# Scatters on four semaphores, zero fill in rows of 1792 bytes, merged one-hots and selections, and loads of an edge pass ahead of the store of sums

## The edit

The scatters count on four semaphores in turn, and each waits until the one four before it has landed; the other waits on scatters follow this. GpSimd no longer waits for the counts to be made before it goes on. The zero fill writes rows of 448 f32 (1792 bytes) instead of 64 (256 bytes). The two one-hots of a chunk lie side by side and are made by one VectorE operation instead of two; the rows of slots lie in chunk order in DRAM, so that a chunk of an edge pass takes one transfer and one comparison instead of two. In the edge passes SyncE loads windows 0 and 1 first, and then stores the sums of window w-2 among the loads of window w, after the fifth chunk. A semaphore that nobody waited for is gone.

```diff
 FT = WT // FCH
+LIVE = 4
+PUTS = WT // LIVE
 CH = 7
...
 CHUNKS_R = -(-NB // RB)
+ZW = 448
+PAIR = 2 * CH
 EPS = 1e-5
...
         mark = sb("mark", [1, 8])
-        zero = sb("zero", [P, H + 1])
+        zero = sb("zero", [P, ZW])
...
         psplit0 = carve(0, NB * 3 * (D + 1), bf16)
-        ohs_c = [carve(19 + 1.75 * c, CH * P, bf16) for c in range(NC)]
-        oht_c = [carve(31.25 + 1.75 * c, CH * P, bf16) for c in range(NC)]
+        hot_c = [carve(19 + 3.5 * c, PAIR * P, bf16) for c in range(NC)]
+        ohs_c = [hot[:, 0:CH * P] for hot in hot_c]
+        oht_c = [hot[:, CH * P:PAIR * P] for hot in hot_c]
         ctw = [carve(43.5 + 12.25 * i, NB * P, bf16) for i in range(2)]
...
         qtab = carve(98, NB * H)
-        selS = [carve(73.5 + 1.75 * c, CH * P, bf16) for c in range(NC)]
-        selT = [carve(85.75 + 1.75 * c, CH * P, bf16) for c in range(NC)]
+        sel_c = [carve(73.5 + 3.5 * c, PAIR * P, bf16) for c in range(NC)]
+        selS = [sel[:, 0:CH * P] for sel in sel_c]
+        selT = [sel[:, CH * P:PAIR * P] for sel in sel_c]
         sumT = [carve(98 + 1.75 * c, CH * P, bf16) for c in range(NC)]
...
         fwin_in = [sem(f"fwin_in{i}") for i in range(2)]
-        feat_put = [sem(f"feat_put{i}") for i in range(2)]
+        feat_put = [sem(f"feat_put{i}") for i in range(LIVE)]
         placed_ready = sem("placed_ready")
...
         gate_made = sem("gate_made")
-        msg_made = sem("msg_made")
         msg_hi = sem("msg_hi")
...
             for i in range(NC):
-                z = feat_slot[i * (FROWS // NC):(i + 1) * (FROWS // NC), :].rearrange("(p r) f -> p r f", p=P)
-                sp.dma_start(z, zero[:, 0:D].rearrange("p (a f) -> p a f", a=1).to_broadcast((P, FROWS // NC // P, D)))\
+                rows = FROWS // NC * D // P // ZW
+                z = feat_slot[i * (FROWS // NC):(i + 1) * (FROWS // NC), :].rearrange("(p r a) f -> p r (a f)", p=P, r=rows)
+                sp.dma_start(z, zero[:, :].rearrange("p (a f) -> p a f", a=1).to_broadcast((P, rows, ZW)))\
                     .then_inc(filled[int(i > 0)], 16)
...
-                def load(w):
-                    if k == 4:
-                        for h in range(2):
-                            sp.wait_ge(feat_put[h], w * (FCH // 2 * FT * 16) + FCH // 2 * FT * 16)
+                def load(w, between=None):
                     for c in range(NC):
-                        if not isinstance(w, int):
+                        if not isinstance(w, int) or w > 0:
                             sp.wait_ge(pre_made, w * NC + (m * GB + c + 1 - NC))
-                        for kk, to in ((0, selS[c]), (1, selT[c])):
-                            row = slot_rows[bass.ds(w, 1), kk * NB + c * CH:kk * NB + (c + 1) * CH, :]
-                            sp.dma_start(to, row.rearrange("a k s -> a (k s)").to_broadcast((P, CH * P))).then_inc(slot_in[c], 16)
+                        rows = slot_rows[bass.ds(w, 1), c * PAIR:(c + 1) * PAIR, :]
+                        sp.dma_start(sel_c[c], rows.rearrange("a k s -> a (k s)").to_broadcast((P, PAIR * P))).then_inc(slot_in[c], 16)
                         if k == 4:
+                            if c == 0:
+                                for i in range(LIVE):
+                                    sp.wait_ge(feat_put[i], w * (PUTS * 16) + PUTS * 16)
                             fs = feat_slot.rearrange("(w p b) f -> w p (b f)", w=NB, p=P)
...
                                 .then_inc(slot_in[c], 16)
+                        if between is not None and c == 4:
+                            store(between)
...
                 load(0)
-                with sp.Fori(1, NB) as w:
-                    load(w)
-                    store(w - 1)
+                load(1)
+                with sp.Fori(2, NB) as w:
+                    load(w, w - 2)
+                store(NB - 2)
                 store(NB - 1)
...
+            def puts_before(i, n):
+
+                return (n - i + LIVE - 1) // LIVE
+
             def fetch(w, c):
...
                 if not isinstance(w, int) or w > 0 or c >= 2:
-                    pool.wait_ge(feat_put[h], w * (FCH // 2 * FT * 16) + c // 2 * FT * 16)
+                    for i in range(LIVE):
+                        pool.wait_ge(feat_put[i], w * (PUTS * 16) + puts_before(i, (c - 1) * FT) * 16)
                 pool.dma_start(fwin[h].rearrange("p (t f) -> p t f", t=FT),
...
                 if not isinstance(w, int) or w >= 2:
-                    for h in range(2):
-                        pool.wait_ge(feat_put[h], w * (FCH // 2 * FT * 16) - FCH // 2 * FT * 16)
+                    for i in range(LIVE):
+                        pool.wait_ge(feat_put[i], w * (PUTS * 16) - PUTS * 16)
                 pool.dma_start(sidx_p[odd][:, :], sidx_w[:, bass.ds(w * WT, WT)]).then_inc(sidx_kept, 16)
...
                         n = c * FT + t
+                        i = n % LIVE
+                        if not isinstance(w, int) or w > 0 or n >= LIVE:
+                            pool.wait_ge(feat_put[i], w * (PUTS * 16) + n // LIVE * 16)
+                            pool.nop(nofuse=True)
                         pool.indirect_dma_start(
...
                             fwin[h][:, t * D:(t + 1) * D], None, bounds_check=FROWS - 1, oob_is_err=False)\
-                            .then_inc(feat_put[h], 16)
-                        if t == 2 and c < FCH - 1:
+                            .then_inc(feat_put[i], 16)
+                        if t == 4 and c < FCH - 1:
                             fetch(w, c + 1)
-                        if t == 2 and c == FCH - 1 and more:
+                        if t == 4 and c == FCH - 1 and more:
                             fetch(w + 1, 0)
-                        if t == 5 and c == FCH - 1 and more:
+                        if t == 6 and c == FCH - 1 and more:
                             fetch_rows(w + 1, 1 - odd)
...
             pool.wait_ge(filled[1], 16 * (NC - 1))
-            with pool.Fori(3, 5) as i:
-                put_features(i * 2, 0)
-                put_features(i * 2 + 1, 1)
-            pool.wait_ge(cs_made, NB * NC)
-            with pool.Fori(5, NB // 2) as i:
+            with pool.Fori(3, NB // 2) as i:
                 put_features(i * 2, 0)
...
                     at = 2048 + (c + odd) % 2 * 512
-                    pe.wait_ge(slot_in[c], 48 * w + 48)
+                    pe.wait_ge(slot_in[c], 32 * w + 32)
                     if later(w, c, 2):
...
                         act.wait_ge(rows_made, w)
-                    o = PS[:, 3072:3072 + 2 * NB4].rearrange("p (k b) -> p k b", k=2)[:, :, 0:NB]
-                    nc.scalar.activation(sd1[:, 0:2 * NB].rearrange("p (k b) -> p k b", k=2), o, ACT.Copy)
-                    nc.scalar.activation(SD[:, bass.ds(w * (2 * NB), 2 * NB)].rearrange("p (k b) -> p k b", k=2), o, ACT.Copy)\
+                    o = PS[:, 3072:3072 + 2 * NB4].rearrange("p (k b) -> p k b", k=2)[:, :, 0:NB].rearrange("p k (c j) -> p k c j", c=NC)
+                    nc.scalar.activation(sd1[:, 0:2 * NB].rearrange("p (c k j) -> p k c j", c=NC, k=2), o, ACT.Copy)
+                    nc.scalar.activation(SD[:, bass.ds(w * (2 * NB), 2 * NB)].rearrange("p (c k j) -> p k c j", c=NC, k=2), o, ACT.Copy)\
                         .then_inc(sd_kept, 1)
...
                     if k == 4:
-                        nc.scalar.activation(hid[i], PS[:, at:at + CH * P], ACT.Relu).then_inc(msg_made, 1)
+                        nc.scalar.activation(hid[i], PS[:, at:at + CH * P], ACT.Relu)
                         nc.scalar.activation(parts3[i][:, 0:n], PS[:, at:at + CH * P], ACT.Relu).then_inc(pre_free, 1)
...
                         dve.wait_ge(sd4_made, w + 1)
-                    for k, to in ((0, ohs_c[c]), (1, oht_c[c])):
-                        at = (k * NB + c * CH) * 4
-                        last = V.tensor_tensor(
-                            to.rearrange("p (b s a) -> p b s a", b=CH, a=4),
-                            sd4[odd][:, at:at + CH * 4].rearrange("p (b s a) -> p b s a", s=1, a=4).to_broadcast((P, CH, P // 4, 4)),
-                            iota1[:, :].rearrange("p (b s a) -> p b s a", b=1, a=4).to_broadcast((P, CH, P // 4, 4)), ALU.is_equal)
-                    last.then_inc(hot_made, 1)
+                    V.tensor_tensor(
+                        hot_c[c].rearrange("p (b s a) -> p b s a", b=PAIR, a=4),
+                        sd4[odd][:, c * PAIR * 4:(c + 1) * PAIR * 4].rearrange("p (b s a) -> p b s a", s=1, a=4)
+                        .to_broadcast((P, PAIR, P // 4, 4)),
+                        iota1[:, :].rearrange("p (b s a) -> p b s a", b=1, a=4).to_broadcast((P, PAIR, P // 4, 4)), ALU.is_equal)\
+                        .then_inc(hot_made, 1)
...
-                    dve.wait_ge(slot_in[c], 48 * w + 48 if k == 4 else 32 * w + (48 * NB + 32))
-                    V.tensor_scalar(selS[c], selS[c], pnum1[:, 0:1], None, ALU.is_equal)
```

(9 more changed lines are left out.)

## What the kernel has to compute

```python
edge_index = jnp.stack([src, dst])
x = _layernorm(x + _L0(x, edge_index))              # hypergraph convolution, twice
x = _layernorm(x + _L1(x, edge_attr_64, src, dst))  # edge network
x = _layernorm(x + _L2(x, edge_index))              # gated messages
x = _layernorm(x + _L3(x, edge_index))              # normalised sum over neighbours

# _L1: edge network
edge_in = jnp.concatenate([edges, nodes[receivers], nodes[senders]], axis=-1)
h = jax.nn.relu(edge_in @ We1 + be1)
new_edges = h @ We2 + be2
agg = segment_sum(new_edges, receivers)
# _L2: gated messages
gate = jax.nn.sigmoid(k[dst] + q[src])
agg = segment_sum(gate * v[src], dst)
```

## Baseline

| what | value |
| --- | --- |
| timed, median of 3 runs | 5509.07 us (5475.67 to 5522.33) |
| span of the profiled execution | 7358.4 us |
| PE (TensorE) busy | 4866.3 us, 66% |
| DVE (VectorE) busy | 3454.7 us, 47% |
| ACT (ScalarE) busy | 2501.9 us, 34% |
| POOL (GpSimd) busy | 2368.3 us, 32% |
| DMA | 1103.68 MB, mean 150 GB/s |
| 1764 scatters (L753) | 1855.7 us busy on POOL, mean 1052 ns |

### Profiler output for the unedited kernel

The page is one execution under the profiler, slowest core; times in us unless marked ns, Lnnn a source line. Parts: engine busy times, 40 slices in busy tenths (PEclk is TensorE's granted clock), DMA queues, the critical chain, the costliest instruction groups (busy, mean ns, idle before and its releaser), DMA issues.

```text
span 7358.4 us, 157880 instructions
## 1 busy us (share of the span) xinstructions
PE 4866.3 (66%) x61948; PEld 4161.5 (57%) x61948; DVE 3454.7 (47%) x5668; ACT 2501.9 (34%) x3821; POOL 2368.3 (32%) x2387
## 2 busy tenths in 40 slices
PE   2773599623332223328959999999999758877857
PEld 2662488511220112117948888878878657777757
DVE  7992488200000000001046666666666468888842
ACT  1332499200000000000035555555555345555520
POOL 0787400577777777771000000000000013333310
PEclk9666799755555555558979999999999779999989
DMA  7963477722332222327933343443433144444457
GB/s 150 222 140 103 165 290 287 236 74 89 108 111 75 81 88 93 110 88 312 389 123 118 125 132 116 129 129 114 135 122 121 46 157 144 141 144 148 150 193 306
DMA packets 802722, 1103.68 MB, mean 150 GB/s; under 512 B 428155, under 2 KB 708081, under 8 KB 794988
## 3 DMA queue, kind: packets, MB, share of 16 engines
q1 hardware_dynamic: 721658, 986.29, 41.0%
q0 software_dynamic: 73696, 111.71, 5.3%
q10 hardware_dynamic: 7056, 0.91, 0.1%
HBM read 788.30 MB, written 314.35 MB: 150 GB/s over the span
## 4 chain that ended last, share of the span: by engine, by line
PE 35%; issue 26%; another core or an unknown queue 13%; DVE 9%; ACT 5%; DMA 5%; POOL 4%; SPq 2%; DVEq 0%; POOLq 0%; ACTq 0%
PE PS L1052 8%; POOL arena L685 4%; PE PS L1137 4%; PE PS L1141 4%; PE PS L1161 4%; PE PS L1089 4%; PE PS L1148 4%; DMA arena<-feat_slot 3%; PE PS L988 2%; PE PS L1120 2%; DVE arena L1726 1%; ACT arena L1343 1%; PE PS L827 1%; ACT arena L1347 1%
## 5 line engine op out<-in xcount | busy, mean ns | idle before, releaser
L753 POOL DMA_INDIRECT feat_slot<-SK,sidx_p x1764 | 1855.7, 1052 | 1060.5 <-issue 1039.8
L1137 PE MATMUL PS<-arena 128*128 128x128 bf16 x14406 | 1471.6, 222 | 271.6 <-DVE arena L1965 269.2
L1052 PE MATMUL PS<-arena 128*128 128x192 bf16 (+1 forms) x7203 | 832.8, 266 | 1028.1 <-issue 908.2
L1141 PE MATMUL PS<-arena 128*128 (+2 forms) x14406 | 1437.7, 209 | 1.9
L685 POOL TENSOR_TENSOR arena<-arena 128x448 bf16<-128x448 f32 x343 | 360.6, 1051 | 3349.2 <-ACT arena L1443 3349.2
L1052 PEld LDWEIGHTS PS<-arena 128*128 128x128 bf16 x7203 | 648.4, 103 | 1213.5 <-issue 1099.1
L1137 PEld LDWEIGHTS PS<-arena 128*128 128x128 bf16 x14406 | 976.9, 99 | 348.9 <-issue 170.6
L1141 PEld LDWEIGHTS PS<-arena 128*128 128x128 bf16 x14406 | 971.9, 100 | 4.3
L1985 DVE TENSOR_TENSOR arena<-arena 128x896 f32<-128x896 f32 (+1 forms) x686 | 588.3, 858 | 544.9 <-ACT arena L1435 540.1
L1443 ACT ACTIVATE arena<-arena 128x896 bf16<-128x896 f32 (+1 forms) x686 | 523.8, 764 | 634.4 <-DVE arena L1985 634.4
L1161 PE MATMUL PS<-arena 128*128 128x384 bf16 (+1 forms) x4802 | 705.8, 287 | 7.8 <-POOL arena L685 4.0
(11 more groups left out here) (238 smaller groups left out, 6438.0 us busy)
## 6 DMA issues: line engine op xcount, KB each, us to landing
arena<-slot_rows SPq DMA_DIRECT2D x1372, 224.0 KB, 4.5
arena<-cnt_t SPq DMA_DIRECT2D x147, 896.0 KB
arena<-cnt_t SPq DMA_DIRECT2D x147, 672.0 KB
feat_slot<-zero SPq DMA_DIRECT2D x7, 10976.0 KB, 54.0
cnt_t<-arena SPq DMA_DIRECT2D x49, 1568.0 KB
cnt_s<-arena SPq DMA_DIRECT2D x49, 1568.0 KB
arena<-feat_slot SPq DMA_DIRECT2D x343, 224.0 KB, 5.1
SK<-in_edge_attr_dram POOLq DMA_DIRECT2D x196, 288.0 KB
```

What stands on the lines that cost most here:

```text
L753: pool.indirect_dma_start(feat_slot, bass.IndirectOffsetOnAxis(ap=sidx_p[odd][:, n:n + 1].bitcast(u32), axis=0), fwin[h][:, t * D:(t + 1) ...
L1052: last = nc.tensor.matmul(PS[:, at:at + w3], ring[u % RING][:, of:of + P], esplit[:, (i * CH + w) * w3:(i * CH + w + 1) * w3], start=u == ...
L1137: last = nc.tensor.matmul(PS[:, to:to + P], selS[c][:, cut], qsplit[:, (b * 3 + s) * H:(b * 3 + s + 1) * H], start=s == 0 and (k != 4 or j ...
L1141: last = nc.tensor.matmul(PS[:, to:to + w_], selT[c][:, cut], dsplit[:, bass.ds(w * (3 * w_) + s * w_, w_)], start=False, stop=k != 4 and ...
```

## Timing with the edit

Run time went down by 2.8%.

The changed kernel took 5352.24 us (median; 5330.45 to 5356.11), the kernel before 5506.11 us: a ratio of 0.9718 (of the means, as all ratios here), 95% interval 0.9682 to 0.9755, so it is 154 us faster by the medians. The profiled execution took 5354.5 us and agrees with the timed ones.

A forecast was written before the change was run, and what follows sets the result against it. The prediction saw the main effect in the layer-1 edge pass, where TensorE is busy for 1779 of 1912 us and waits for features behind SyncE's store. Sum: 5509 - 160 - 14 + 15 = 5350 us, range 5230 to 5470.

The forecast's parts named there:

- that term: Layer-1 edge pass: loads issued ahead of the store remove nearly all of TensorE's 194.4 us of waits for features; about -160 us.
- The term for the merged comparison: Layer-2 pass, VectorE working 881 of 1060 us: one comparison instead of two saves 40 ns a chunk, 343 times; about -14 us.
- The term for scatters beside the counts: Stretch with the counts: scatters now also run beside them and cost an estimated 3% of 495 us; about +15 us.
- The limit of four: Scatters: the limit rarely bites, since each keeps GpSimd busy for 972 ns and four cover about 4 us.
- The faster zero fill: Zero fill: ends earlier, but VectorE is full beside it (158 of 160 us), so nothing on the path.
- The disturbance in the profile of before: Scatters' stretch, 1330 to 3350 us: the profiled execution's extra 1850 us taken as mostly the profile's, so change costed elsewhere.

## Review

### Why the prediction was right in its sum, and which terms of it were not

**The main cause: in the layer-1 edge pass SyncE no longer issues the loads of a window behind the store of the sums.** With this order alone in the kernel before, the time fell from 5503.8 to 5348.9 us (ratio 0.9718), the ratio of the whole change; with the old order put back into the changed kernel it was 5509.1 us (0.9993). SyncE works through its queue in order. In the old order it stood at the wait for the sums for 21.8 us of every window (1044.0 us in 48 waits), so that the loads of the next window were issued only when TensorE was about to ask for them. TensorE then waited for features that land 6.0 us after issue: with the old order the pass took 2042.8 us, with the new one 1883.3 us, a difference of 159.5 us or 3.3 us a window.

**The size of that term came out, 160 us forecast and 159.5 measured, but not by what it was made of: in part this was luck.** It was read as 3.9 us a window from the 194.4 us for which TensorE waited for features in the trace of before, nearly all of which was counted as gained. One of those 50 waits, of 66.3 us, is the start of the pass, and it stayed (68.8 us after): the other 49 held 128 us, 2.6 us each. TensorE then had no other long wait, the forecast said; yet 22 waits with 37.6 us in all, whose cause the profile doesn't name, came up where the features no longer held it. What made up for this was left out of the forecast: TensorE's clock. With only the old order put back into the changed kernel, TensorE's idle time in the pass was 101.8 us longer (216.3 against 114.5 us), and its busy time 57.7 us longer for the same 22981 matmuls (1826.5 against 1768.8 us, mean clock 0.95 against 0.98). Behind a wait of 3.5 us for features it worked at a mean clock of 0.61 for the next 4.1 us; behind the 1.9 us that stand in the same place in the changed kernel the clock was 1.00. In the kernel before, whose trace had no scatters beside this pass, the busy time was 1817.8 us at a mean clock of 0.96, so the lower clock was in that trace as well.

**The term for the merged comparison was wrong: 14 us were forecast for the layer-2 pass, none came.** The pass took 1141.8 us before and 1141.6 us after, though one comparison of 682 ns replaced two of 450 and 447 ns. VectorE was busy for 881 of 1060 us, and the step that failed was to read this as a bound. VectorE's next operation, the residual, needs ScalarE's bf16 copy of the gated messages, and the comparisons fill the time until that copy is there. One chunk of the layer-2 pass in the timeline of the kernel before (start, us; L1979 gates, L1951 and L1952 compare, L1441 is ScalarE's copy, L1985 the residual):

```profile
6499.56 0.62 DVE L1979 TENSOR_TENSOR arena<-arena,PS 128x448 f32<-128x448 f32 x1 [0.54 <-ACT arena L1438]
...
6500.10 0.45 DVE L1951 TENSOR_SCALAR arena<-arena,pnum 128x896 bf16<-128x896 bf16 x1
...
6500.22 0.58 ACT L1441 ACTIVATE arena<-arena 128x448 bf16<-128x448 f32 x1 [0.69 <-DVE arena L1979]
...
6500.46 0.45 DVE L1952 TENSOR_SCALAR arena<-arena,pnum 128x896 bf16<-128x896 bf16 x1
...
6500.82 0.63 DVE L1985 TENSOR_TENSOR arena<-arena 128x448 f32<-128x448 f32 x1
```

And in the changed kernel (L1990 gates, L1963 compares, L1454 copies, L1996 is the residual):

```profile
4499.77 0.62 DVE L1990 TENSOR_TENSOR arena<-arena,PS 128x448 f32<-128x448 f32 x1 [0.54 <-ACT arena L1451]
...
4500.31 0.68 DVE L1963 TENSOR_SCALAR arena<-arena,pnum 128x1792 bf16<-128x1792 bf16 x1
...
4500.42 0.58 ACT L1454 ACTIVATE arena<-arena 128x448 bf16<-128x448 f32 x1 [0.69 <-DVE arena L1990]
...
4501.03 0.63 DVE L1996 TENSOR_TENSOR arena<-arena 128x448 f32<-128x448 f32 x1
```

Before, the residual starts 1.26 us after the gate (6499.56 to 6500.82), just behind the end of the copy (6500.80); after, it starts 1.26 us after the gate as well (4499.77 to 4501.03). The time that the merged comparison saves is spent waiting for the copy: VectorE's idle time before the residual (last column, us) grew from 1.3 to 15.6 us, by about the 14 us that were forecast as a gain.

```profile
L1985 DVE TENSOR_TENSOR arena<-arena 128x448 f32<-128x448 f32 x331 | 206.2, 623 | 1.3 <-ACT arena L1441 1.3
L1996 DVE TENSOR_TENSOR arena<-arena 128x448 f32<-128x448 f32 x326 | 203.9, 625 | 15.6 <-ACT arena L1454 1.3
```

**The term for scatters beside the counts was wrong too: 15 us were forecast, none came.** The stretch with the counts took 589.0 us with the order alone and 587.4 us with the whole change, which also merges the one-hots there. With only the wait for the counts put back into the changed kernel, no scatter ran from 1000 to 1100 us, and TensorE did 1340 matmuls in these 100 us; with scatters beside them it did 1341. These two misses had opposite signs and cancelled, which is why the sum, 5350 us, lay closer to 5352 us than its terms deserve.

**The limit of four doesn't rarely bite: it made GpSimd wait 317.4 us.** The step took every scatter to have landed by the time of four more, about 4 us; 308 times it had not, though the scatters came to a mean of 1279 ns and not 972. All the same it lies off the path: the last scatter started at 3488 us, 234 us before the last load of features (3722 us), and SyncE's waits in the layer-1 pass hold none for a scatter. Without the limit the last scatter started at 3277 us. No run showed a gain from the limit, and none shows a cost: without it the time was 5317.9 us, with a ratio of 0.9619 to 0.9721 against 0.9682 to 0.9755, but 42 of the 50 us between the two profiled executions lie in two stretches that ran at a higher clock, and the longer of them, the products of layer 0, was no longer with the limit kept and only the wait for the counts put back (714.9 us, against 723.6 without the limit and 743.6 in the changed kernel).

**The faster zero fill was rightly left out of the sum.** With rows of 256 bytes it moved about 220 GB/s and kept the DMA full until 455 us; with rows of 1792 bytes it moved about 380 GB/s and was over at about 300 us; the ranking, which VectorE bounds (158 of 160 us), ended at 552 and 554 us. On this the Trainium skill, DMA: Bandwidth & Descriptors, section Specifications, says that transfers under 512 bytes are done as read-modify-write and don't reach the line rate; the two rates agree in that the short rows moved at the lower one, and on the read-modify-write no run here shows anything.

**The disturbance in the profile of before was judged rightly as no part of the timed kernel, but not its origin.** It was put down to taking the profile. With the scatters of the kernel before and the new order alone the profiled execution took 5334.4 us, and 13 other executions of the kernel before had spans of 5491.8 to 5525.9 us. It belonged to that one execution; what disturbed it wasn't tried.

### What to carry to other kernels

A queue that is worked through in order holds every load behind the wait of a store: look for the engine whose waits are long and whose loads come just before they are needed, and put the next loads ahead of the store. Waits can cost more than their length, so compare the busy time for the same matmuls as well: here 57.7 of 159.5 us were TensorE's work at a lower clock behind the waits. A merged operation gains nothing where the operation behind it waits for another engine; read in the timeline what starts the next operation before a busy share is taken for a bound. Where a profile is far longer than the timed runs, take only those stretches from it that don't hold the disturbance.

### What was not expected of the hardware

In the stretch between the two edge passes the same 493 matmuls ran at one of two mean clocks: 0.67 in the changed kernel (busy 98.33 us, 130.6 us in all) and 0.83 without the limit (75.88 us, 108.4 us in all); with the order alone it was 108.4 us too. Both are means over stretches at 2.4 and 1.2 GHz: behind an idle time in the middle TensorE worked at 1.2 GHz for the last 52 us in the changed kernel (clock 0.50), and almost all of the last 28 us at 2.4 GHz without the limit (0.97). This came after a pass in which TensorE was busy for 94% of the time at a mean clock of 0.98. The changed kernel's line:

```profile
3768.30:3898.90 130.60, 98.33 (x493) 84.07 (x493) 42.59 (x51) 27.84 (x41) 0.00 (x0) 0.67 0.06 25
```

The other three traces, the one of before among them, had 131.0 to 131.1 us here. What decides between the two wasn't tried; a difference of some 22 us between two executions can come from this stretch alone.
